# A factorization recommender on one core: ids first, more idle matmuls, look-ups by table pairs, W loads that wait for rows, and a new order

## The diff under test

The first ids move to the head of SP's queue. The second set of hot ids goes behind the first four tables, two Ws (not one) stand ahead of the second four, and the next six Ws wait until units of part 0 have been gathered (two Ws for each of the first three finished units). `look_up` goes over the pairs of tables first and over the pieces within. The compares become steps of `ORDER` (`o0.0` to `o1.1`, four compares each). The idle matmuls are 12, the scratch memory for GpSimd's DMA descriptors is 8 KB, not 4, and C's ring has 13 buffers, not 14. A set becomes an ordered dict where waits are listed. And `ORDER` is new throughout: other letters for groups (C 47, A 49, D 19, P 9; before 49, 46, 20, 9), other places for gathers, turns and the MLP's steps.

```diff
 ORDER = [
-    "0g11 0g9 0g9 0g8 0g8 0g10 0g11 h0 0:22D 0g10 0g6 h1 0:23A 0t8-11 0g6 0g7 0:29A 0g7 0g1 0g0 0:28C 0:17D 0:27A",
...
-    "3:1C 3:28P 3t8-9a 3=27 f2 3=21 z2 3:8A 3:6P 3:22C 3=28 3=8 3:0A 3:17P 3:11A 3:30A 3=6 3=24 3=13 3:7D 3:9P 3:2C",
-    "3=7 3=17 3:23A 3:12P 3=15 3=4 3=20 3=9 3=1 3=0 3=30 3=11 3=22 3=2 l1.3 3=23 3:5D 3:10P 3:25D l1.1 e l1.0a l1.2a",
-    "v 3=12 3=25 3=5 d 3=10 f3 z3 m1 l2.0a l2.1a l2.2 l2.3 n1 m2a n2",
+    "0g8 0g9 0g8 0g9 0g7 o0.0 o0.1 0g6 0g6 h0a 0g7 o1.0 0g11 0g11 o1.1 0g10 h1 0g10 0:21A 0g1 0t6-9a 0g0 0:27D 0g0",
+    "0:12A 0:22C 0=21 u 0g1 0=27 0t10-11a 0:30A 0:23C 0=12 0:28C 0=30 0g5 0g3 0:24A 0g4 0=23 0=22 0t0-1 0:2C 0:29C",
+    "0:18A 0:17C 0g5 0:9C 0=29 0:16A 0g4 1g6 0g3 0:20A 0:6C 0=17 0=24 0g2 0g2 0=2 1g8 0=18 0:11A 1g8 0=16 1g10 0=20",
...
+    "3:25C 3=29 3:8P 3:1C 3:0A 3=17 3=13 3=21 3=8 3:3P 3:6C 3:27C 3=1 3:4P 3=3 3:16A 3:11A 3:7P 3=25 3=27 3=6 3=0",
+    "3=4 n0 3=10 3=14 3=7 3:5A 3=11 3:19A 3:22P l1.0 l1.2 e v 3=9 l1.1 3=5 3=22 3:15D 3=16 3:12P 3:26D 3=19 l1.3",
+    "3=15 3=26 3=12 m1a d f3 z3 n1 l2.0 l2.1 l2.2 l2.3 m2a n2",
 ]
-ACT_GROUPS = [23, 21, 11, 29, 27, 3, 0, 18, 19, 8, 14, 30]
+ACT_GROUPS = [30, 18, 24, 19, 11, 16, 0, 5, 13, 21, 20, 12, 15, 9]
...
 W_ORDER = [g for part, g in MAINS if part == 0]
+ROWS_ORDER = [step[2] for step in STEPS if step[:2] == ("gather", 0)]
+
+GATHERED = [n for i, n in enumerate(ROWS_ORDER) if n in ROWS_ORDER[:i]]
 
...
-COL_BUFS = 14
+W_FIRST = len(HOT_FIELDS) // 4
+COL_BUFS = 13
...
-        hot_ids = prod_act[:, ACT_BUFS - 1, :, :].bitcast(I32).rearrange("p e d -> p (e d)").rearrange("p (f b) -> p f b", b=PB)
-        whole = ([w1[:, i, :] for i in range(4)]
-                 + [t[:, 2 * i:2 * i + 2, :].rearrange("p c b -> p (c b)") for t in (w2, h1) for i in (0, 1)])
+        id_homes = [prod_act[:, ACT_BUFS - 1, 8 * i:8 * i + 8, :].rearrange("p e d -> p (e d)") for i in (0, 1)]
+        id_homes.append(h2.rearrange("p c b -> p (c b)"))
+        hot_ids = [t.bitcast(I32).rearrange("p (f b) -> p f b", b=PB) for t in id_homes]
+        whole = [w1[:, i, :] for i in range(4)]
+        whole += [t[:, 2 * i:2 * i + 2, :].rearrange("p c b -> p (c b)") for t in (w2, h1) for i in (0, 1)]
+        whole += [prod_pool[:, i // 2, 8 * (i % 2):8 * (i % 2) + 8, :].rearrange("p e d -> p (e d)") for i in range(4)]
...
-            for d in range(2):
-                sp.dma_start(hot_ids[:, 4 * d:4 * d + 4, :], a["hot_ids"][4 * d:4 * d + 4, :].unsqueeze(0).to_broadcast([P, 4, PB])
+            def load_ids(d):
+                sp.dma_start(hot_ids[d], a["hot_ids"][4 * d:4 * d + 4, :].unsqueeze(0).to_broadcast([P, 4, PB])
                              ).then_inc(hot_ids_loaded[d], 16)
+
+            sp.dma_start(ids[:, 0, :], a["ids"][:P, :]).then_inc(ids_loaded, 16)
+            load_ids(0)
             load_hot(0)
-            load_w(W_ORDER[0])
-            load_hot(1)
+            for d in range(1, HOT_SETS):
+                load_ids(d)
+                load_w(W_ORDER[d - 1])
+                if d == HOT_SETS - 1:
+                    load_w(W_ORDER[d])
+                load_hot(d)
             sp.dma_start(ids[:, 1:, :], a["ids"][P:, :].rearrange("(t p) f -> p t f", p=P)).then_inc(later_ids_loaded, 16)
-            for k, g in enumerate(W_ORDER):
-                if k == 0:
-                    continue
-                if k >= W_AHEAD:
+            for k in range(W_FIRST, NG):
+                if k < W_AHEAD:
+                    sp.wait_ge(*rows_there(0, GATHERED[(k - 2) // 2]))
+                else:
                     for t in taken(ITEM[0, W_ORDER[k - W_AHEAD]]):
                         sp.wait_ge(*t)
-                load_w(g)
+                load_w(W_ORDER[k])
             sp.wait_ge(dense_zero, 1)
             for k, (r, u) in enumerate(a["dense_rows"]):
                 sp.dma_start(z[r:r + 1, 2 + u, :], a["dense_t"][k:k + 1, :]).then_inc(dense_loaded, 16)
-            for item in set(HOT_OF.values()):
+            for item in HOTS:
                 for t in taken(item):
                     sp.wait_ge(*t)
...
         @block.scalar
         def _(act):
-            act.dma_start(ids[:, 0, :], a["ids"][:P, :]).then_inc(ids_loaded, 16)
             act.wait_ge(selector_ready, 1)
...
             dve.tensor_copy(row_cast[:], row_no[:]).then_inc(row_cast_ready, 1)
             dve.memset(z[:, 2:, :], 0.0).then_inc(dense_zero, 1)
             dve.wait_ge(row_cast_ready, 1)
-            for d in range(2):
-                dve.wait_ge(hot_ids_loaded[d], 16)
-                for k in range(HOT_PER):
-                    dve.tensor_scalar(hot[:, 4 * d:4 * d + 4, k, :], hot_ids[:, 4 * d:4 * d + 4, :], row_cast[:, k:k + 1], None,
-                                      ALU.is_equal).then_inc(hot_made, 1)
             sure = set()
...
+            def compare(d, half):
+                if half == 0:
+                    dve.wait_ge(hot_ids_loaded[d], 16)
+                for k in range(HOT_PER // 2 * half, HOT_PER // 2 * half + HOT_PER // 2):
+                    dve.tensor_scalar(hot[:, 4 * d:4 * d + 4, k, :], hot_ids[d], row_cast[:, k:k + 1], None, ALU.is_equal
+                                      ).then_inc(hot_made, 1)
 
...
+                elif c + COL_FROM >= COL_BUFS:
+
+                    looked_up((c + COL_FROM - COL_BUFS) // 4)
                 turned(part, others(g))
...
             def warm_up():
                 pe.wait_ge(ident_ready, 1)
-                for _ in range(8):
+                for _ in range(12):
                     pe.matmul(slot(ITEMS[0])[:, BANK:BANK + P], ident[:], ident[:], start=True, stop=True)
 
             def look_up(item):
                 d = item[1]
-                for k in range(HOT_PER):
-                    pe.wait_ge(hot_made, HOT_PER * d + k + 1)
-                    for j in (0, 1):
-                        if k == 0:
-                            pe.wait_ge(tables_loaded[2 * d + j], 32)
+                for j in (0, 1):
+                    pe.wait_ge(tables_loaded[2 * d + j], 32)
+                    for k in range(HOT_PER):
+                        if j == 0:
+                            pe.wait_ge(hot_made, COMPARED.index((d, 2 * k // HOT_PER)) * (HOT_PER // 2) + k % (HOT_PER // 2) + 1)
                         for h in range(2):
                             i = 4 * d + 2 * j + h
                             mm = pe.matmul(slot(item)[D * h:D * h + D, PB * j:PB * j + PB], hot_tables[i][:, k, :],
@@ -781,7 +813,7 @@
...
-    nc = bacc.Bacc("TRN2", target_bir_lowering=False, num_devices=1, dynamic_dma_scratch_size=4096)
+    nc = bacc.Bacc("TRN2", target_bir_lowering=False, num_devices=1, dynamic_dma_scratch_size=8192)
```

More of the change, by code:

```diff
@@ L31 @@
 HOT_FROM = NP - len(HOT_FIELDS) // 2
+HOT_SETS = len(HOT_FIELDS) // 4
 HOT_ROWS, HOT_PER = 1024, 8
@@ L86, in step_of @@
         return ("turn", part, ends[0], ends[-1] - ends[0] + 1, by_act)
-    if kind == "l":
-        span, k = rest.split(".")
-        return ("l1", int(span), int(k), by_act)
+    if kind in "lo":
+        n, k = rest.split(".")
+        return ("l1", int(n), int(k), by_act) if kind == "l" else ("compare", int(n), int(k))
     names = {"h": "hot", "f": "fold", "z": "z", "m": "l2", "n": "l3"}
@@ L102 @@
 DONE = {item: i + 1 for i, item in enumerate(ITEMS)}
+COMPARED = [step[1:] for step in STEPS if step[0] == "compare"]
 ITEM = {item[1:3]: item for item in ITEMS if item[0] == "main"}
@@ L137 @@
 SLOT_OF, BEFORE = places()
+HOTS = [item for item in ITEMS if item[0] == "hot"]
 HOT_OF = {n: item for item in ITEMS if item[0] == "hot" for n in (HOT_FROM + 2 * item[1], HOT_FROM + 2 * item[1] + 1)}
@@ L248, in build @@
         later_ids_loaded = sem("later_ids_loaded")
-        hot_ids_loaded = [sem(f"hot_ids_loaded{d}") for d in range(2)]
+        hot_ids_loaded = [sem(f"hot_ids_loaded{d}") for d in range(HOT_SETS)]
         tables_loaded = [sem(f"tables_loaded{n}") for n in range(HOT_FROM, NP)]
@@ L456, in _ @@
                 elif kind == "unturn":
-                    act.activation(rows[:, 0, HOT_FROM:, :, :].rearrange("p n h d -> p (n h d)"), slot(step)[:, :BANK], ACT.Copy
+                    act.activation(rows[:, 0, HOT_FROM:, :, :].rearrange("p n h d -> p (n h d)"), slot(step)[:, :P * (NP - HOT_FROM)], ACT.Copy
                                    ).then_inc(act_taken, 1)
@@ L483, in _ @@
             dve.wait_ge(row_cast_ready, 1)
-            for d in range(2):
-                dve.wait_ge(hot_ids_loaded[d], 16)
-                for k in range(HOT_PER):
-                    dve.tensor_scalar(hot[:, 4 * d:4 * d + 4, k, :], hot_ids[:, 4 * d:4 * d + 4, :], row_cast[:, k:k + 1], None,
-                                      ALU.is_equal).then_inc(hot_made, 1)
             sure = set()
             def turned(part, units):
-                for item in {TURN_OF[part, n] for n in units}:
+                for item in dict.fromkeys(TURN_OF[part, n] for n in units):
                     if item not in sure:
```

(10 more changed lines are left out.)

## The program it belongs to

```python
e = jnp.stack([tbl_f[ids[:, f]] for f in range(32)], axis=1)   # 512 x 32 x 64, f32
left = jnp.einsum('bpd,pde->bpe', xi, W)      # xi, xj: the 496 pairs (i, j), i < j, of the 32 fields; W: 496 x 64 x 64
z = jnp.sum(left * xj, axis=-1)               # 512 x 496
h = jnp.concatenate([z, dense_ctx], axis=1)   # 512 x 512
h = jnp.maximum(h @ W_top1 + b_top1, 0.0)     # 512
h = jnp.maximum(h @ W_top2 + b_top2, 0.0)     # 256
y = h @ W_top3                                # 512 x 1
```

## Where the time went without the edit

| | us |
|---|---|
| median of 3 runs (lowest, highest) | 203.65 (203.06, 204.18) |
| the profiled execution | 203.78 |
| its span, from the first to the last instruction | 201.8 |
| busy in the span: PE, DVE, ACT, POOL | 192.0, 181.3, 165.9, 145.8 |

### Profiler output for the unedited kernel

One profiled execution on the slowest core, in us unless ns is written; L12 is line 12 of the kernel. 1 busy time (PEld: TensorE's weight loads), 2 busy tenths in 40 slices (PEclk: granted clock), 3 DMA queues, 4 the chain that ended last, 5 costly groups with the idle time before them and its releaser, 6 DMA issues.

```text
span 201.8 us, 7019 instructions
## 1 busy us (share of the span) xinstructions
PE 192.0 (95%) x2388; PEld 158.0 (78%) x2388; DVE 181.3 (90%) x193; ACT 165.9 (82%) x1500; POOL 145.8 (72%) x181
## 2 busy tenths in 40 slices
PE   6399979999999999999999999999999999999994
PEld 6298757788867889787788778897976878777993
DVE  3913899999999999999999999999999999999921
ACT  6000483969999999999989898999999999999920
POOL 2877777777777777777777777777777948889800
PEclk9999999999999999999999999999999999999999
DMA  5994477886482111111111111111111000000000
GB/s 142 358 369 141 129 224 204 242 276 194 135 314 60 26 31 26 30 31 26 29 28 29 28 28 29 26 31 26 31 26 29 15 3 2 5 0 6 0 0 3
DMA packets 11100, 16.82 MB, mean 83 GB/s; under 512 B 3624, under 2 KB 3624, under 8 KB 10936
## 3 DMA queue, kind: packets, MB, share of 16 engines
q1 hardware_dynamic: 7080, 12.41, 18.8%
q0 software_dynamic: 3840, 3.94, 9.7%
q10 hardware_dynamic: 144, 0.02, 0.1%
HBM read 16.36 MB, written 0.00 MB: 81 GB/s over the span
## 4 chain that ended last, share of the span: by engine, by line
PE 73%; DVE 10%; issue 6%; ACT 6%; DMA 3%; SPq 1%; DVEq 0%; ACTq 0%
PE left L682 24%; PE left L692 20%; PE zsum L705 12%; ACT prod_act L425 5%; PE left L643 5%; DVE prod_act L539 4%; DMA w<-tbl_dram 3%; PE left L755 3%; PE left L671 3%; PE left L765 2%; PE left L660 2%; PE zsum L713 2%; DVE prod_col L556 2%; DVE sums L581 1%; DVE prod_dve L539 1%
## 5 line engine op out<-in xcount | busy, mean ns | idle before, releaser
L425 ACT ACTIVATE prod_act<-prod_act 128x64 f32<-128x64 f32 x736 | 152.9, 568 | 18.6 <-DVE prod_act L539 18.6
L425 ACT ACTIVATION_READ_ACCUMULATOR prod_act<-prod_act 128x1 f32 x736 | 150.5, 480 | 0.0
L378 POOL DMA_INDIRECT rows<-tbl_dram,ids x120 | 116.0, 967 | 39.5 <-issue 33.5
L682 PE MATMUL left<-w,xt 64*128 64x256 f32 (+1 forms) x592 | 72.0, 378 | 1.6 <-DVE prod_act L539 0.8
L682 PEld LDWEIGHTS left<-w,xt 64*128 64x128 f32 x592 | 51.7, 187 | 12.8 <-issue 4.0
L556 DVE TENSOR_TENSOR prod_col<-left,xt 128x1024 f32<-128x1024 f32 x44 | 52.3, 1215 | 0.8 <-PE left L692 0.4
L692 PEld LDWEIGHTS left<-xt,w 64*128 64x128 f32 x784 | 48.0, 188 | 4.9 <-DVE prod_act L539 2.0
L692 PE MATMUL left<-xt,w 64*128 64x128 f32 x784 | 50.9, 276 | 0.3 <-DVE prod_act L539 0.2
L539 DVE TENSOR_TENSOR prod_act<-left,rows 128x1024 f32<-128x1024 f32 x42 | 50.3, 1215 | 0.8 <-PE left L682 0.6
L391 POOL TENSOR_TENSOR prod_pool<-prod_pool 128x512 f32<-128x512 f32 (+4 forms) x45 | 27.4, 608 | 5.1 <-DVE prod_pool L539 2.3
L705 PE MATMUL zsum<-prod_col,selector 128*32 128x256 f32 x392 | 25.5, 384 | 0.0
(11 more groups left out here) (49 smaller groups left out, 106.4 us busy)
## 6 DMA issues: line engine op xcount, KB each, us to landing
w<-pair_w_dram SPq DMA_DIRECT2D x31, 256.0 KB, 3.5
rows<-tbl_dram,ids POOLq DMA_INDIRECT x120, 2.5
w<-tbl_dram SPq DMA_DIRECT2D x6, 256.0 KB, 5.8
w<-w_top_dram SPq DMA_DIRECT2D x1, 1024.0 KB
prod_act<-hot_ids_dram SPq DMA_DIRECT2D x2, 256.0 KB, 4.4
h<-tbl_dram SPq DMA_DIRECT2D x2, 256.0 KB, 6.5
w<-w_top_dram SPq DMA_DIRECT2D x1, 512.0 KB
z<-dense_t_dram SPq DMA_DIRECT2D x16, 2.0 KB
```

The costliest lines, as they stand in the source:

```text
L378: pool.indirect_dma_start(out=rows[:, part % ROW_BUFS, n, h, :], out_offset=None, in_=a[f"tbl_{f}"], in_offset=bass.IndirectOffsetOnAxis(a ...
L425: op = act.activation(p, p, ACT.Copy, accum_out=act_sums[:, k:k + 1])
L682: mm = pe.matmul(slot(item)[:, col:col + P * per], xt[own, part % 2, GROUPS[g][i][0], :], w[own, g, i:i + per, :], start=True, stop=True)
```

## Measured

Faster: a run takes 1.6% less time than it did.

The changed kernel takes **200.28 us** (median of 4 runs, 200.10 to 200.62) where the kernel before, in the same comparison, takes 203.57 (203.06 to 204.18): a ratio of 0.9842 [0.9818, 0.9867]. A later repeat (e11) gave 200.59. The profiled execution took 200.62 us with a span of 198.5; that of before had a span of 201.8, so 3.3 us are to be found.

The account below looks back on a forecast made before the run. DVE was taken to bound the middle, with slack only at the two ends. Front gain 1.6 us, middle +0.4 and a shorter tail put the span at 199.05, 2.75 earlier, so 200.9 us; range 198.9 to 203.0.

Parts of the forecast that it names:

- Ids first: Front: first ids at the head of SP's queue start the gathers at 3.6 us instead of 4.77, 1.2 earlier.
- Scratch and compares: Front: the third gather's stall put on DVE's compares, the larger scratch at nothing; the eighth gather ends at 15.5 us.
- own warning sign: Front: gathers all at 0.94 us would show the forecast wrong, the scratch store being the stall's cause.
- Landing: Front: gathered rows land 2.5 us in the median, 5.9 at worst; rows for 0:21A there at 18.1 us.
- the start: Front: DVE's equivalent unbroken start at 18.7 us instead of 20.30, a gain of 1.6 us; first product at 18.2.
- Tables, idle matmuls, W: Front: first look-up from 8.4 us, second tables there at 11.8, held-back W loads cost nothing.
- The four matmuls: Front: 1.9 us more PE warm-up, to 7.2 us, gives look-ups the fast rate; 0:21A ready at 17.0, not 19.0.
- Middle: DVE's run under the new order: one D sum less, more take-ups, one turn copy less; together +0.4 us.
- Tail: End: m1 ahead of early layer 1 and fold; sums end at 190.7, fold to last layer 1 about 1.1 us.
- ACT as the rival: Sums: ACT takes DVE's place, 0.9 us of waiting allowed, time up to 206.5 us; chance 0.09.
- All of the front: Front rival: start 17.4, gathers without the stall, PE at its fast rate; 1.3 us better, 199.6; chance 0.18.

Follow-up runs that it names:

- e11: The changed kernel run once more, unaltered, beside two other runs: 200.59 us, ratio 0.9866.
- e5: The changed kernel with the first ids back on ACT's queue: 203.12 us, ratio 0.9970.
- e2: The kernel before the change with 8 KB of scratch instead of 4 and 13 column buffers instead of 14: 203.57 us, ratio 1.0008.
- e1: The changed kernel with 4 KB of scratch instead of 8: 200.79 us, ratio 0.9867.
- e9: The changed kernel with the second hot ids right behind the first, so the sixteen compares run as one block: 201.48 us, ratio 0.9908.
- e3: The changed kernel with m1 back behind the fold and n1 behind layer 1, as before the change: 202.08 us, ratio 0.9926.
- e4: The changed kernel with the old ORDER and ACT_GROUPS, the compares put in as steps: 201.00 us, ratio 0.9872.
- e6: The changed kernel without the wait of the third to eighth W for gathered rows: 200.81 us, ratio 0.9877.
- e8: The changed kernel with the old nesting of the look-ups, pieces outside and pairs of tables inside: 201.18 us, ratio 0.9877.
- e7: The changed kernel with 8 idle matmuls instead of 12: 200.38 us, ratio 0.9847.
- e10: The changed kernel with units 6 and 7 gathered first and 0:21A between the look-ups, 27D's sum ahead of the turn: 200.56 us, ratio 0.9863.
- e12: The changed kernel with 0:21A between the look-ups, and row u and 0:30A right behind 0:27D: 200.38 us, ratio 0.9859.

## Review

### Why the prediction was right, and where it was not

**Ids first.** Right in kind, too small: 3.6 was forecast, with 3.3 as the early end; gathers start at 2.83. The ids, at the head of the queue, land 1.80 us after their issue (the chain: 0.74 to 2.55), faster than the quickest gather, which I had taken as the bound. What I did not see is that PE's clock depends on it (e5).

**Scratch and compares.** Right: e2 has the stall with 8 KB, e1 has none with 4, and every caught gather ends 0.12 us behind DVE's compares (before, e2, e9, e3, and e4's, 15.34 against 15.22). The Trainium skill, "SBUF — State Buffer", section "A bandwidth-pool intuition that's wrong (but worth ruling out)", tells of a GpSimd-issued DMA beside a DVE copy that stays blocked until about 115 ns behind the end of the DVE instruction; the 0.12 us agree in size, but here they follow a block of eight or sixteen instructions. The forecast's own warning sign, gathers all short "then it was the store", was a wrong reading: they are short without the larger store too (e1). I had the pause let one gather through; in the profile after it lets all of them, and the eighth ends at 13.75, not 15.5.

**Landing.** The term that was mis-sized most. I took the median of the gathers, 2.5 us, and added it to the eighth's end, though the view counts from a gather's start. The eighth's rows came 4.85 us after its end and 6.03 after its start (the chain: 12.57 to 18.60). It is no outlier: the held-back Ws mark when the third, fourth and seventh gathers have landed (11.23, 12.94, 17.17), 4.8, 5.0 and 4.9 us after these ended (6.42, 7.97, 12.26). The 5.9 in the same row was the front's number, the median that of the emptier middle. The two errors, 1.75 too late and 2.35 too short, left the first product at 18.72 against 18.2, and the start at 19.06 against 18.7. A right sum with wrong terms, and so in part luck. The two terms do not simply add, either: in e9 the eighth gather ended at 15.23, near the forecast's 15.5, and the first product had its rows by 18.25. In the six profiles with the ids at the head in which the first product waits for rows (after, e1, e3, e6, e9, e11) the eighth gather ends between 13.65 and 15.23 and the product starts between 18.22 and 18.94, not in the same order. Nor is it simply that all DMA engines are full; the stretch just ahead of the landing, with the columns of e5:

```profile
17.00:18.00 1.00, 0.97 (x10) 0.61 (x8) 0.32 (x1) 0.00 (x0) 0.69 (x2) 1.00 0.17 47
```

At a DMA share of 0.17 most of the 16 engines have nothing to do while the last of the rows are still missing. What holds these is open.

**Tables, idle matmuls, W.** The first look-up starts at 7.35, not 8.4. The second tables came at 13.1 and, by e8, 14.8, not at 11.8; the look-ups still end where forecast (11.3 and 16.85, by 11 to 14 and 15.5 to 17.5), 0:21A is ready at 17.9 (17 to 19). W's wait at nothing is right within 0.5 us (e6). The four matmuls give PE the fast rate in the first look-up (3.94 against 5.25 us, e7), and as forecast this does not carry the time. The Trainium skill, "TensorE: Matmul & The Clock Gate", Part 1, says that PE's clock is throttled by default and that activity releases it; the two times agree with that.

**Middle.** Wrong in sign: +0.4 forecast, -0.66 measured. DVE's run from its first product to its last sum, with the columns of e4's line:

```profile
18.72:190.01 171.29, 170.30 (x166) 1.00 0.27 71
```

With 124 products in it, against the old run's 123, it is to be held against 170.48 + 1.13 = 171.61: 0.32 less. Of that 0.25 is idle (0.99 here, 170.48 - 169.24 = 1.24 before) and 0.07 work: three take-ups (DVE's steps that put layer 1's result into `h`) at width 256 and two at 128 cost about 0.39 and 0.26 from start to start, not the durations of 0.47 and 0.34 that I took the earlier trace rows, which is 0.40 less and makes the work equal. The other 0.34 are the two lost moments behind the first product, which I count to the start. So the error of 1.06 is 0.40 + 0.07 + 0.25 + 0.34.

**Tail.** Right: the fold 0.34 behind the sums (0.35 to 1.0 forecast), 1.20 to the last layer 1 (1.1), 6.95 from there to the end (6.88). e3 confirms the size: its old place costs 1.46 us from the last sum to the end, where the change won 1.40 (9.89 to 8.49).

**ACT as the rival.** It does not take DVE's place: ready at 189.69 (190.1 forecast), 0.66 us ahead of the fold. ACT's waits (total, times, longest), against the earlier trace rows:

```profile
ACT xt L479 <- PE left L692: 8.3, 3, 7.3
```

7.3 of it is the first turn, ahead of its first sums; 1.0 is left of the 6.5. *All of the front* did not come either, though both of its conditions held (gathers without the stall, PE at its fast rate). The reason is one that I had not priced: the new first group waits for both look-ups and for the last of eight gathers (e4).

In all: the start 0.36 worse than forecast, the middle 1.06 better, the tail 0.16 worse (0.10 and 0.07): 0.54, which is the span of 198.5 against 199.05.

### What to carry to other kernels

Take a transfer's landing time from the stretch in which it is issued, not from the median over the run, and count it from where the view counts; at the front it was 5.75 to 6.21 us from a gather's start, against a median of 2.5. Look for the price of a stall where the work behind it runs out: in e9 that was 10 us behind the first product. Where several engines end together, work can be put into the hole of one that waits (e3: 1.46 us won by moving 2.05), and taking one of them out of the way gains nothing. A product moved into the idle front helps only if the next waits (a PSUM buffer, the turns, the gathers' pace) move with it (e10, e12).
